# Gather and pooling product on fp16 halves, and the score transposes moved into the rank count

### What is the reference?

```python
normed = _ln(hidden_states, g1, b1)
scores = jax.nn.sigmoid(jnp.einsum('bld,d->bl', normed, Wr) + br)
_, idx = jax.lax.top_k(-scores, k)              # k = 10 of 64 nodes
q = (normed @ Wq + bq)   # used only for the chosen nodes
...
attn_out = ctx @ Wo + bo
w = scores / (jnp.sum(scores, axis=1, keepdims=True) + 1e-06)
pooled = jnp.einsum('bl,bld->bd', w, normed)
mix_out = (normed + scores[..., None] * pooled[:, None, :]) @ Wm + bm
merged = jnp.where(attn_mask[..., None], attn_out, mix_out)
```

### What was edited?

`nh` is kept in fp32 for its transposes and is also made as two fp16 halves: ScalarE applies the norm a second time for the high half, and GpSimd subtracts for the low half. Z becomes two fp16 matrices: the selection columns stand in the first alone, the score columns in both. The product becomes 36 fp16 products in place of 12 in fp32. The selection transposes run in fp16. The score rows are written before the rank count instead of after it, and their transposes stand ahead of the product. One of GpSimd's two clears of `qB` goes behind the subtractions.

```diff
-        nh = y
+        nh = space_p[:, :].rearrange("p (t d) -> p t d", d=D)
+        nh_halves = [space_n[:, h * TILES * D // 2:(h + 1) * TILES * D // 2].bitcast(F16)
+                     .rearrange("p (t d) -> p t d", d=D) for h in range(2)]
...
-        Z = sb("Z", [P, TILES * ZW + 112])
+        Z = [sb(f"Z_{h}", [P, TILES * ZW + 112], F16) for h in ("hi", "lo")]
...
@@ GpSimd
-                for h in range(2):
-                    pl.memset(qB[h].bitcast(F32), 0.0).then_inc(s["qB_clear"], 1)
+                pl.memset(qB[1].bitcast(F32), 0.0).then_inc(s["qB_clear"], 1)
+                for t in range(TILES):
+                    pl.wait_ge(s["nh_hi"], count(g, TILES, t + 1))
+                    pl.tensor_tensor(nh_halves[1][:, t, :], nh[:, t, :], nh_halves[0][:, t, :], ALU.subtract)\
+                      .then_inc(s["nh_lo"], 1)
+                pl.wait_ge(s["nh_lo"], count(g, TILES, TILES))
+                pl.wait_ge(s["t2_ps"], count(g, TILES, TILES))
+                rest(3)
+                pl.memset(qB[0].bitcast(F32), 0.0).then_inc(s["qB_clear"], 1)
...
@@ ScalarE
                     act.wait_ge(s["norm2"], count(g, TILES, t + 1))
+                    act.wait_ge(s["pt_ps"], count(g, TILES, 3 if t < 2 else 4))
...
                 v2_high(3)
                 for t in range(TILES):
+                    nh_high(t)
+                for t in range(TILES):
                     act.activation(hid[:, t, :], x1[:, t, :], ACT.Identity, bias=norm2[4][:, t, 0:1],
...
+                act.wait_ge(s["y3T_ps"], count(g, 1, 1))
+                act.activation(sT[:, :], bank(Y3T_BANK, 96), ACT.Copy, accum_out=ssum[:, :]).then_inc(s["sT_hi"], 1)
                 act.wait_ge(s["gp_ps"], count(g, 1, 1))
...
                 act.wait_ge(s["selT_ps"], count(g, 1, 1))
-                act.copy(selT[:, :], bank(SELT_BANK, SELN)).then_inc(s["selT_set"], 1)
-                act.wait_ge(s["y3T_ps"], count(g, 1, 1))
-                act.activation(sT[:, :], bank(Y3T_BANK, 96), ACT.Copy, accum_out=ssum[:, :]).then_inc(s["sT_hi"], 1)
+                act.copy(selT[:, :], bank(SELT_BANK, SELN, GROUP // 2).bitcast(F16)).then_inc(s["selT_set"], 1)
...
@@ VectorE
                 last.then_inc(s["diag_set"], 1)
+                halves = half.unsqueeze(1).to_broadcast([P, TILES, 2])
+                scores2 = score[:, :].unsqueeze(2).to_broadcast([P, TILES, 2])
+                for v in Y3_score:
+                    last = dve.tensor_tensor(v, halves, scores2, ALU.mult)
+                last.then_inc(s["y3_set"], 1)
+                for e in range(2):
+                    steps.done(dve.tensor_scalar(Z_score[e], score[:, :].unsqueeze(2), half[:, e:e + 1], None, ALU.mult))
                 v2_low(3)
+                steps.settle()
+                for e in range(2):
+                    dve.scalar_tensor_tensor(Z_score_lo[e], score[:, :].unsqueeze(2), half[:, e:e + 1], Z_score[e],
+                                             ALU.mult, ALU.subtract)
...
                 dve.tensor_tensor(Z_sel, iota.unsqueeze(1).to_broadcast([P, TILES, 2 * TOPK]),
-                                  rank[:, :].unsqueeze(2).to_broadcast([P, TILES, 2 * TOPK]), ALU.is_equal)
-                halves = half.unsqueeze(1).to_broadcast([P, TILES, 2])
-                scores2 = score[:, :].unsqueeze(2).to_broadcast([P, TILES, 2])
-                for v in Y3_score:
-                    dve.tensor_tensor(v, halves, scores2, ALU.mult)
-                dve.tensor_tensor(Z_score, halves, scores2, ALU.mult).then_inc(s["z_set"], 1)
+                                  rank[:, :].unsqueeze(2).to_broadcast([P, TILES, 2 * TOPK]), ALU.is_equal)\
+                   .then_inc(s["z_set"], 1)
...
@@ TensorE
                 keys2(2)
                 also(FFN_1)
+                pe.wait_ge(s["y3_set"], count(g, 1, 1))
+                pe.wait_ge(s["v2_lo"], count(g, TILES, TILES))
+                for t in range(TILES):
+                    last = pe.transpose(bank(Y3T_BANK, 96)[:, t * P:(t + 1) * P], Y3_tiles[:, t, :], ident)
+                last.then_inc(s["y3T_ps"], 1)
                 fill(FILL[8])
 
+                pe.wait_ge(s["nh_lo"], count(g, TILES, TILES))
                 pe.wait_ge(s["z_set"], count(g, 1, 1))
                 for c in range(KC):
+                    o = bank(GP_BANK)[:, c * ZW:(c + 1) * ZW]
                     for t in range(TILES):
-                        last = pe.matmul(bank(GP_BANK)[:, c * ZW:(c + 1) * ZW], nh[:, t, c * P:(c + 1) * P],
-                                         Z_tiles[:, t, :], start=(t == 0), stop=(t == TILES - 1))
+                        part = [nh_halves[h][:, t, c * P:(c + 1) * P] for h in range(2)]
+                        pe.matmul(o, part[0], Z_tiles[:, t, :], start=(t == 0), stop=False)
+                        pe.matmul(o[:, SELN:ZW], part[0], Z_lows[:, t, :], start=False, stop=False)
+                        last = pe.matmul(o, part[1], Z_tiles[:, t, :], start=False, stop=(t == TILES - 1))
                 last.then_inc(s["gp_ps"], 1)
-                for t in range(TILES):
-                    last = pe.transpose(bank(SELT_BANK, SELN)[:, t * P:(t + 1) * P], Z_tiles[:, t, 0:SELN], ident)
+                if first:
+                    pe.wait_ge(s["ident_set"], 1)
+                pe.wait_ge(s["k2_lo"], count(g, KC, 1))
+                for t in range(TILES):
+                    last = pe.transpose(bank(SELT_BANK, SELN, GROUP // 2).bitcast(F16)[:, t * P:(t + 1) * P],
+                                        Z_tiles[:, t, 0:SELN], ident_h[:, :])
                 last.then_inc(s["selT_ps"], 1)
-                pe.wait_ge(s["k2_lo"], count(g, KC, 1))
-                for t in range(TILES):
-                    last = pe.transpose(bank(Y3T_BANK, 96)[:, t * P:(t + 1) * P], Y3_tiles[:, t, :], ident)
-                last.then_inc(s["y3T_ps"], 1)
```

More of the change, by code:

```diff
@@ L76, in gnn_ffn_kernel @@
         pause = sb("pause", [P, 1])
-        spent = sb("spent", [P, 3])
+        spent = sb("spent", [P, 4])
         beta_bc = sb("beta_bc", [P, 1])
@@ L150, in gnn_ffn_kernel @@
         unchosen = sb("unchosen", [P, TILES])
-        Z = sb("Z", [P, TILES * ZW + 112])
+        Z = [sb(f"Z_{h}", [P, TILES * ZW + 112], F16) for h in ("hi", "lo")]
+        ident_h = sb("ident_h", [P, P], F16)
         Y3 = sb("Y3", [P, TILES * 96 + 80])
@@ L199, in along @@
             return buf[:, start:start + n * step].rearrange("p (t k) -> p t k", k=step)[:, :, 0:width]
-        Z_tiles = along(Z, 0, ZW, ZW)
-        Z_sel = along(Z, 0, 2 * TOPK, ZW + 2 * TOPK)
-        Z_score = along(Z, SELN, 2, ZW + 2)
+        Z_tiles = along(Z[0], 0, ZW, ZW)
+        Z_sel = along(Z[0], 0, 2 * TOPK, ZW + 2 * TOPK)
+        Z_lows = along(Z[1], SELN, GB, ZW)
+        Z_score = [along(Z[0], SELN + e, 1, ZW + 2) for e in range(2)]
+        Z_score_lo = [along(Z[1], SELN + e, 1, ZW + 2) for e in range(2)]
         Y3_tiles = along(Y3, 0, 96, 96)
@@ L234, in gnn_ffn_kernel @@
         PV_BANK, T2_BANK, V2_BANK, K2_BANK = [0, 2, 3, 2], [4, 5, 0, 1], [3, 2, 4, 5], [0, 1, 3]
-        BC_BANK, GP_BANK, SELT_BANK, Y3T_BANK, Q2_BANK, PW_BANK, S2_BANK = 2, 4, 5, 0, 1, 3, 2
+        BC_BANK, GP_BANK, SELT_BANK, Y3T_BANK, Q2_BANK, PW_BANK, S2_BANK = 2, 4, 0, 5, 1, 3, 2
         PT2_BANK, CX_BANK, O_BANK, MIX_BANK, SC_BANK, T3_BANK = 4, 0, 3, [3, 4, 5, 0], [0, 3, 1, 2], [0, 3, 2, 4]
@@ L241, in gnn_ffn_kernel @@
         PARAMS_IN = 16 * 17
-        POOL_SETUP = 9
+        POOL_SETUP = 10
         names = """const_in params_in vec_ps setup_dve setup_pool w_in0 w_in1 w_in2 w_in3 w_in4
@@ L254, in gnn_ffn_kernel @@
             p2_shift p2_exp p2_set pt2_ps p2T_hi p2T_lo cx_ps ctx_hi ctx_lo o_ps A_set A_hi A_lo
-            mix_ps sc_ps mix_read h_ready stats3 norm3 n2_ready t3_ps n2T_hi n2T_lo resid_set
+            nh_hi nh_lo y3_set ident_set mix_ps sc_ps mix_read h_ready stats3 norm3 n2_ready t3_ps n2T_hi n2T_lo resid_set
             f1_ps f1_hi f1_lo f2_ps o_ready out_done dve_step pool_step x1b_set""".split()
@@ L484, in _ @@
             pl.memset(R[:, :], 0.0).then_inc(s["setup_pool"], 1)
-            pl.memset(Z[:, :], 0.0).then_inc(s["setup_pool"], 1)
+            for h in range(2):
+                pl.memset(Z[h][:, :], 0.0).then_inc(s["setup_pool"], 1)
             pl.memset(minus_half[:, :], -0.5).then_inc(s["setup_pool"], 1)
@@ L702, in normed, with nh_high @@
                     act.wait_ge(s["norm2"], count(g, TILES, t + 1))
+                    act.wait_ge(s["pt_ps"], count(g, TILES, 3 if t < 2 else 4))
                     act.activation(nh[:, t, :], x1[:, t, :], ACT.Identity, bias=norm2[4][:, t, 1:2],
                                    scale=norm2[3][:, t, 1:2]).then_inc(s["nh_ready"], 1)
+                def nh_high(t):
+                    act.activation(nh_halves[0][:, t, :], x1[:, t, :], ACT.Identity, bias=norm2[4][:, t, 1:2],
+                                   scale=norm2[3][:, t, 1:2]).then_inc(s["nh_hi"], 1)
                 def v2_high(t):
@@ L816, in _ @@
```

(25 more changed lines are left out.)

### What did one profiled run look like?

The page is one execution under the profiler, slowest core; times in us unless marked ns, Lnnn a source line. Parts: engine busy times, 40 slices in busy tenths (PEclk is TensorE's granted clock), DMA queues, the critical chain, the costliest instruction groups (busy, mean ns, idle before and its releaser), DMA issues.

```text
span 2071.8 us, 39531 instructions
## 1 busy us (share of the span) xinstructions
PE 1946.1 (94%) x14929; PEld 1201.7 (58%) x14929; DVE 1146.2 (55%) x3073; ACT 939.1 (45%) x1713; POOL 731.9 (35%) x994
## 2 busy tenths in 40 slices
PE   7789999999999999999999999999999999999988
PEld 4655646566564665646566465665646556465654
DVE  6763728457373663737547274572737647274550
ACT  4544454444535434454444544444354444545432
POOL 3332433334234322443334333332343334334322
PEclk9989999999999999999999999999999999999989
DMA  5211101110101101011101111101011111011000
GB/s 173 61 47 20 34 17 34 32 22 28 24 27 32 34 24 21 26 28 34 32 17 34 21 30 32 34 17 24 26 32 34 29 20 34 18 33 32 17 16 16
DMA packets 123085, 65.59 MB, mean 32 GB/s; under 512 B 99802, under 2 KB 122932, under 8 KB 122932
## 3 DMA queue, kind: packets, MB, share of 16 engines
q1 hardware_dynamic: 122932, 63.19, 12.4%
HBM read 25.01 MB, written 12.58 MB: 18 GB/s over the span
## 4 chain that ended last, share of the span: by engine, by line
PE 72%; DVE 15%; issue 5%; ACT 4%; POOL 2%; SPq 1%; DMA 0%; POOLq 0%; ACTq 0%; DVEq 0%
PE psum L1239 35%; PE psum L1306 14%; PE psum L1396 5%; PE psum L1422 3%; PE psum L1518 3%; PE psum L1534 3%; PE psum L1489 2%; PE psum L1406 2%; PE psum L1247 2%; DVE space_g L1052 2%; DVE space_u L1114 1%; DVE ctxT_lo L1177 1%; PE psum L1565 1%; DVE bn L883 1%; DVE space_k L1196 1%
## 5 line engine op out<-in xcount | busy, mean ns | idle before, releaser
L504 POOL TENSOR_TENSOR hT_lo<-space_g,hT_hi 128x512 f16<-128x512 f32 x192 | 221.7, 1155 | 308.0 <-ACT hT_hi L633 308.0
L958 DVE SCALAR_TENSOR_TENSOR space_q_lo<-psum,vecs,space_q_hi 128x512 f16<-128x512 f32 x48 | 36.0, 751 | 407.4 <-ACT space_q_hi L686 407.4
L1306 PE MATMUL psum<-w_hi,hT_hi 128*128 128x384 f16 x768 | 252.3, 329 | 2.6 <-POOL hT_lo L504 2.6
L1306 PE MATMUL psum<-w_lo,hT_hi 128*128 128x384 f16 x768 | 251.6, 328 | 0.0
L1306 PE MATMUL psum<-w_hi,hT_lo 128*128 128x384 f16 x768 | 251.6, 328 | 0.0
L1239 PE MATMUL psum<-space_q_hi,w_hi 128*128 128x512 f16 x576 | 220.5, 383 | 5.2 <-ACT hT_hi L633 3.6
L557 POOL TENSOR_TENSOR x<-space_g,xin 128x384 f32<-128x384 f32 x64 | 63.9, 999 | 452.2 <-DVE space_g L991 452.2
L1239 PE MATMUL psum<-space_q_lo,w_hi 128*128 128x512 f16 x576 | 220.4, 383 | 0.0
L1239 PE MATMUL psum<-space_q_hi,w_lo 128*128 128x512 f16 x576 | 220.2, 382 | 0.0
L496 POOL TENSOR_TENSOR rstd<-ve,minus_half 128x1 f32<-128x1 f32 (+1 forms) x192 | 115.5, 602 | 221.0 <-DVE neg_mean L892 218.8
L632 ACT ACTIVATE space_g<-psum,vecs 128x512 f32<-128x512 f32 x192 | 131.9, 687 | 124.9 <-PE psum L1239 124.8
(11 more groups left out here) (243 smaller groups left out, 4689.9 us busy)
## 6 DMA issues: line engine op xcount, KB each, us to landing
vB<-space_v SPq DMA_DIRECT2D x256, 49.5 KB, 2.0
xin<-x_dram SPq DMA_DIRECT2D x16, 768.0 KB, 4.7
kB<-space_k SPq DMA_DIRECT2D x256, 48.0 KB, 2.0
out_dram<-resid SPq DMA_DIRECT2D x16, 768.0 KB, 3.4
hT_hi<-L_ffn_W_dram SPq DMA_DIRECT2D x4, 576.0 KB, 4.6
adj_in<-adj_dram SPq DMA_DIRECT2D x16, 128.0 KB, 4.5
hT_lo<-L_ffn_W_dram SPq DMA_DIRECT2D x3, 576.0 KB, 3.9
hT_hi<-L_gnn_Wv_dram SPq DMA_DIRECT2D x1, 576.0 KB, 5.7
```

What stands on the lines that cost most here:

```text
L504: pl.tensor_tensor(hT[1][:, m, :], gel[m % 2][:, :], hT[0][:, m, :], ALU.subtract)\
L1306: last = pe.matmul(bank(6 + t % 2, width=D), hT[a][:, m, t * P:(t + 1) * P], w_2[b][:, m, :], start=(n == 0), stop=(n == 3 * HC - 1))
```

### What were the times without the change?

| | |
|---|---|
| time, three runs | 2067.13 us median (2058.11 to 2067.94) |
| span of the profiled execution | 2071.8 us |
| PE (TensorE matmul) busy | 1946.1 us, 94% |
| DVE (VectorE) busy | 1146.2 us, 55% |
| ACT (ScalarE) busy | 939.1 us, 45% |
| POOL (GpSimd) busy | 731.9 us, 35% |
| mean granted TensorE clock | 0.979 |
| chain that ended last | PE 72%, DVE 15%, issue 5%, ACT 4%, POOL 2% |

### Did it help?

Change in run time: +4.2%.

The changed kernel takes 2153.25 us (2150.35 to 2154.07), the kernel before 2065.68 us in the same comparison: a ratio of 1.042, 95% interval 1.040 to 1.045, so 87.6 us slower. The profiled execution took 2153.7 us, with a span of 2151.9 us.

What follows compares the result with a forecast made beforehand. VectorE was taken to pace the changed stretch, with TensorE nearly full. Per group, minus 0.26 and plus 0.3 us gave nothing, the last group perhaps gaining 1 us: 2064 us, range 2046 to 2081.

Steps and rivals of the forecast that it cites:

- three more small operations: On VectorE before the product may start: three added small operations per group, roughly 0.1 us each, plus 0.3 us.
- its way to a slower end: Two new score-half operations held up beside GpSimd, some 0.6 us each: 1 us a group, about 2083 us; slower had 0.20.
- its sum has 0.3 us: Per group, VectorE: minus 0.26 us from the sT wait, plus 0.3 us for three small operations, hence nothing.
- GpSimd's new subtractions take the place of its four additions: Beside diag, GpSimd's subtractions replace its additions, so that slow stretch stays at 2.38 us for four operations.
- a shorter product would only wait for VectorE: Product already ends at 1106.69, VectorE begins gat_lo at 1107.49; almost none of the saving was expected on the path.
- forecast 1.5: On TensorE, the new 36 fp16 products should cost about 1.5 us a group, 1.4 us less than the fp32 ones.
- the 22 us that it might have brought: The product's saving of 1.4 us a group over 16 groups, if all of it lay on the path.
- The 0.26 us that VectorE waited for sT: VectorE's wait before ssum_e, given back by moving the score transposes ahead of the product: minus 0.26 us a group.

### Why was the prediction wrong?

No change was forecast, 2064 us, at most 2081; it was 2153.25.

**The main cause.** Seven small VectorE operations a group, which write the score rows (three, Y) and the score columns of Z, the selection and score matrix (four), were put into the stretch in which GpSimd runs its long elementwise operations. Five of the seven are held until a GpSimd operation ends. Y went from 158 to 642 ns apiece on average, the new Z halves take 878 and 983 ns. Together that is 84.9 us over the run, and 16.6 us with GpSimd held back until they are done. With GpSimd's subtractions and additions made to wait, and all of the change kept, the kernel took 2040.43 us, faster than before (ratio 0.989, 0.986 to 0.992). With the fp32 product kept and only the score operations moved up, it took 2108.08 us, against 2063.38. So the place of the operations costs the time, and the split product does not.

**The step that failed.** The forecast charged VectorE "three more small operations ... at roughly 0.1 us each, since one lasts 0.16 us", and took the operations that were only moved as free. The row with 0.16 us was from a moment at which GpSimd had nothing to do. In the kernel before, its next operation begins 3 us later, after 3.93 us of idle time, as its timeline shows:

```profile
1106.71 0.55 POOL L496 TENSOR_TENSOR rstd<-ve,minus_half 128x1 f32<-128x1 f32 x1 [3.93 <-DVE neg_mean L892]
```

The rows for the new place were at hand: the four operations that put the scores on a diagonal stand beside GpSimd's additions, and they took 2.38 us. They were held there too: with GpSimd held back in the kernel before, one took 281 ns in place of 656. The forecast named such a hold-up as its way to a slower end, but for two operations at 0.6 us, 1 us a group and 2083 us, and its range ended below that. It was seven operations and 4.3 us a group, where its sum has 0.3 us.

The forecast also said that GpSimd's new subtractions take the place of its four additions beside the diagonal ones, and left that stretch as it was. It did stay as slow (2.38 us before, 2.21 after). But the clear and the additions now come right behind the subtractions: GpSimd works almost without a gap from 1134.92 to 1143.95, 9.0 us, where the additions alone took 3.96 us, and all seven operations fall into that time.

The Trainium skill, "SBUF — State Buffer", section "Who interferes with whom", says that a VectorE instruction with two SBUF inputs contends with a GpSimd instruction that reads SBUF, that one with at most one SBUF input does not unless it runs in a mode that uses both ports, and that in such a mode whoever comes second blocks fully. The traces agree: beside GpSimd's additions the low Z halves, with two SBUF inputs, took 983 ns against 229, and the layer-norm statistics, with one, 0.55 us as ever. The operations held with one SBUF tensor (the diagonal ones and the high Z halves) are of the kind that the section lists for such a mode; which mode they ran in, no run shows.

**What the forecast did not have at all.** The longer wait took TensorE's clock with it. Toward the end of 3.91 us without work the granted clock fell from full speed (2.4 GHz) to half (1.2 GHz), for about 10 us in the group shown. Over the first 1.5 us of the product it was at 0.50 to 0.53 in 15 of the 16 groups, in the kernel before in the first alone. With dummy products that kept TensorE busy through both waits, the clock stayed at full speed and the kernel took 2126.67 us: 26.6 of the 87.6 us were the clock (2153.25 to 2126.67), and the rest, 61 us, the late Z. The traces agree: summed over the 16 groups, the stretch from the scores to the product is 69 us longer than before. With only the first wait filled the time was 2158.51 us, as the clock then fell in the second, 2.45 us of idle time.

The Trainium skill, "TensorE: Matmul & The Clock Gate", section "What's actually happening", describes such a gate with two levels, which is set by how busy the engine has just been. The stretches here agree: 1.00 until late in the wait, 0.50 behind it, and 1.00 again after more work.

**What held.** The forecast said that a shorter product would only wait for VectorE. With GpSimd held back, the product fell from 2.91 to some 1.25 us (forecast 1.5), and the wait behind it grew from 0.38 to 1.50 us. Of the 22 us that it might have brought, about 8 us showed, with GpSimd held back in both kernels (2048.07 and 2040.43 us); in the changed one an operation on the ranks was still held, 0.94 against 0.17 us a group. The 0.26 us that VectorE waited for sT, the transposed score rows, are gone as forecast (4.7 us over the run before, none after), but could not show in the time of the changed kernel, where Z was 4 us late.

### What carries over to other kernels?

Price a VectorE operation at the place to which it moves, not where its row was taken: look up what GpSimd does at that moment, and count nearly one GpSimd operation's remaining length for each small operation, however small. Before splitting work so that GpSimd gets a part, check which VectorE operations on SBUF stand on the critical path beside it (those with two tensors and the `tensor_scalar` ones on 4 or more elements were held here, the statistics and those that read PSUM were not); a wait that delays GpSimd can be the cheaper order (here it was worth 113 us, 2153.25 to 2040.43). And when a wait of a busy TensorE grows to some 2 us or more, reckon with the products behind it at half clock: here that came to 26.6 of 87.6 us.

### What did the runs show of the hardware that was not expected?

A run of back-to-back GpSimd operations let VectorE operations with two SBUF tensors through only at the seams: operations on 4 elements a partition took 983 ns each beside additions that followed each other every 0.96 us, against 229 ns with GpSimd held back. A GpSimd clear, which reads nothing, held `unchosen`, a VectorE operation with a constant operand on 4 elements, for 0.94 us (0.17 us in the kernel before, where GpSimd was idle). And TensorE's clock fell in a wait of 2.45 us, with 0.88 us of waiting and 1.6 us of products ahead of it, and stayed at full speed across waits of 0.89 and 0.30 us in another run. Behind waits of 1.90 us it fell in eight groups of twelve.
